# In the cascade's first step, chunk 1 of group 1 between t's and s's turns and h's parts ahead of tile 1's second norm; the second demodulation spread over later attention steps

**Profiler page.** How to read it: one execution, slowest core, us unless ns; L and a number is a source line. 1 busy time by engine, 2 the same in 40 slices (tenths; PEclk the granted TensorE clock), 3 DMA queues, 4 the chain that set the end, 5 groups by cost and what they waited for, 6 DMA issues and landing times.

```text
span 1028.0 us, 18103 instructions
## 1 busy us (share of the span) xinstructions
PE 980.8 (95%) x6546; PEld 782.0 (76%) x6546; DVE 664.8 (65%) x1213; ACT 489.8 (48%) x765; POOL 693.6 (67%) x634
## 2 busy tenths in 40 slices
PE   6988999999999897999999999999999999999995
PEld 4556777776787676788888887888888888888884
DVE  5787777678768767557557558556666656654542
ACT  2678778676767543333334335324324334333331
POOL 4547667585666347768768768777777777777861
PEclk9999999999999999899999999999999999999998
DMA  9544564463422554232233234124124125223220
GB/s 280 206 133 139 192 241 147 155 210 131 149 91 66 165 201 122 88 111 77 82 113 104 78 107 154 64 93 141 64 83 151 65 68 165 65 77 116 77 75 21
DMA packets 58269, 125.10 MB, mean 122 GB/s; under 512 B 7891, under 2 KB 12117, under 8 KB 57156
## 3 DMA queue, kind: packets, MB, share of 16 engines
q1 hardware_dynamic: 46404, 81.98, 23.8%
q0 software_dynamic: 11776, 41.95, 13.2%
HBM read 105.96 MB, written 17.95 MB: 121 GB/s over the span
## 4 chain that ended last, share of the span: by engine, by line
PE 68%; POOL 9%; issue 7%; DVE 7%; ACT 5%; DMA 3%; SPq 1%; POOLq 0%; DVEq 0%; ACTq 0%
PE ps L592 37%; PE ps_y L599 7%; PE ps_k L674 5%; PE ps_o L599 5%; PE tp L604 5%; DMA xb<-in_x_wide 2%; ACT k_diag L1000 2%; PE ps_s L659 1%; PE ps_v L627 1%; POOL om L1695 1%; PE tp L903 1%; PE ps_z L891 1%; POOL kb L1705 1%; DVE mx L1286 1%; ACT at_diag L1000 1%
## 5 line engine op out<-in xcount | busy, mean ns | idle before, releaser
L1751 POOL TENSOR_TENSOR rstd<-var_eps,half 128x1 f32<-128x1 f32 x95 | 54.3, 571 | 110.9 <-DVE var_eps L1526 110.2
L1193 ACT ACTIVATE g_out<-ps 128x512 f32<-128x512 f32 x32 | 19.1, 598 | 172.4 <-PE ps L983 127.2
L1695 POOL TENSOR_TENSOR om<-om,bc 128x512 f32<-128x512 f32 x32 | 41.3, 1291 | 88.7 <-DVE om L1297 88.7
L1000 ACT ACTIVATE at_diag<-at 32x512 f32<-32x512 f32 x128 | 80.4, 628 | 7.7 <-DVE at L1323 6.1
L1000 ACT ACTIVATE k_diag<-kt 32x512 f32<-32x512 f32 x128 | 80.1, 625 | 1.1
L1532 DVE TENSOR_SCALAR shift_n<-mean_var,rstd 128x1 f32<-128x1 f32 x96 | 20.5, 214 | 92.7 <-POOL rstd L1751 90.3
L1682 POOL TENSOR_SCALAR xb<-xb,bias_o 128x512 f32<-128x512 f32 x32 | 52.5, 1641 | 38.2 <-DMA xb<-in_x_wide 38.1
L1132 ACT ACTIVATE h<-h,shift_n,rstd 128x512 f32<-128x512 f32 x32 | 26.1, 817 | 86.0 <-DVE shift_n L1532 86.0
L1512 DVE TENSOR_TENSOR t_lo<-tp,t_hi 128x512 fp32r<-128x512 f32 x64 | 43.8, 684 | 31.1 <-ACT t_hi L1128 31.1
L592 PE MATMUL ps<-wh_high,t_hi 128*128 128x512 f32 x128 | 51.0, 399 | 4.9 <-DVE t_lo L1512 4.9
L674 PE MATMUL ps_k<-wk_hi,xh 128*128 128x512 f32 x128 | 54.9, 429 | 0.7 <-DVE xl L1337 0.7
(11 more groups left out here) (293 smaller groups left out, 3220.8 us busy)
## 6 DMA issues: line engine op xcount, KB each, us to landing
raw<-in_dec_w SPq DMA_DIRECT2D x30, 512.0 KB, 5.5
x_in<-in_x_turned SPq DMA_DIRECT2D x32, 256.0 KB, 5.0
xb<-in_x_wide SPq DMA_DIRECT2D x32, 256.0 KB, 4.7
x_dram<-xb SPq DMA_DIRECT2D x32, 256.0 KB, 3.5
xt<-x_dram SPq DMA_DIRECT2D x8, 1024.0 KB, 8.1
out<-o SPq DMA_DIRECT2D x32, 256.0 KB, 2.0
raw<-in_int_W SPq DMA_DIRECT2D x7, 1024.0 KB, 6.0
id_rows<-in_id_rows SPq DMA_DIRECT2D x32, 64.0 KB
```

Of the source, the lines that this page charges most:

```text
L1000: last = nc.scalar.activation(dst[g, :, q, :], src[g, :, :], ACT.Copy)
L1695: nc.gpsimd.tensor_tensor(om[:, :], om[:, :], bc[:, STYLE_O, t // TB, :], ALU.mult).then_inc(mix_step, 1)
L1751: nc.gpsimd.tensor_tensor(rstd[:, k:k + 1], var_eps[:, k:k + 1], half[:, :], ALU.pow).then_inc(norm_step[k], 1)
```

**Timings so far.**

| what | value |
|---|---|
| median of 3 runs | 1026.63 us (1023.81 to 1026.82) |
| the profiled execution, its span | 1029.73 us, 1028.0 us |
| TensorE (PE) busy, over the span | 980.8 us, 95% |
| VectorE, ScalarE, GpSimd busy | 664.8 us (65%), 489.8 us (48%), 693.6 us (67%) |
| mean granted TensorE clock | 0.987 |
| cascade's first step on TensorE, from tile 1's x3 turn to tile 2's | 396.38 to 418.06 us |
| chunk 1 of group 1 on TensorE | 418.85 to 421.93 us |
| from an h product's first matmul to the next chunk's first, first step | 412.65 to 418.85 us |
| the same in a later step | 474.19 to 477.94 us |
| stretch of attention step 26 on TensorE | 279.92 to 294.22 us |
| the step 28 after it | 304.04 to 312.70 us |

**Computes.**

```python
x = x + L0(x, cond)   # modulated linear, attention between the 16 heads of a token, modulated linear
x = x + L1(x, cond)   # x @ weight + bias; per batch, weight and bias have rank 30: U @ V
x = x + L2(x, cond)   # styles = cond @ (affine_w * gain).T + affine_b
                      # dcoefs = rsqrt(sum((weight * styles)**2) + 1e-8)      "second demodulation"
                      # clip(((x * styles) @ weight.T) * dcoefs + bias, -256, 256)
x = x + L3(x, ids, cond, ...)
# L3: n(x) is a layer norm without gain
#   h = n(n(x) * pw_g[id] + pw_b[id]) * cp_g[id] + cp_b[id]
#   t = n(x) * tm_g[id] + tm_b[id];   s = n(x) * ms_g[id] + ms_b[id]
#   m, n, r = x + (one row per batch)
#   out = n(silu(cat(w0*h, w1*t, w2*m, w3*n, w4*r, w5*s) @ int_W1 + b1) @ int_W2 + b2) * g + be
```

**Patch.** In the cascade's first step (s = 0) TensorE's chunk 1 of group 1 runs between the turns of t and s, and not in step 1. ScalarE and VectorE finish chunk 0 (`layer2_out`, `layer1_end`) earlier in that step to allow it. ScalarE and VectorE make h's parts and wout's parts (`split("out")`) right after wh's split, ahead of the second norm of tile 1; before, wout's split stood at the end of the step. In attention the steps of the second demodulation (row sum, column sum, biases, the power) move one or two steps later, and u's parts are made in two steps.

```diff
@@ order
         yield "refine", 0
-    yield "split", "out"
@@ PE prepare
                 if s == 24:
                     pe.wait_ge(raw_in[1], 16 * 2)
                     table_product(4, 3)
+                if s == 25:
                     pe.wait_ge(u_step, 10)
                     pe.wait_ge(wsq_ready, 1)
                     pe.wait_ge(style_ready, 4)
...
                 if s == 26:
                     pe.wait_ge(raw_in[2], 16 * 2)
                     table_product(5, 4)
+                if s == 28:
                     pe.wait_ge(demod2_step, 2)
                     column_sum().then_inc(demod2_step, 1)
...
@@ PE refine
-                if ahead and k >= 1 and s != 0:
-                    chunk(g, k - 1)
+                if ahead and k >= 1 and s != 1:
+                    chunk(g, k if s == 0 else k - 1)
@@ ACT prepare
-                if s == 25:
+                if s == 26:
                     act.wait_ge(demod2_step, 1)
                     act.wait_ge(u_stored, 16 * RANK)
                     nc.scalar.activation(row_sums[:, :], ps_x[:, :], ACT.Copy).then_inc(demod2_step, 1)
@@ ACT split
                     act.wait_ge(out_raw_in, 16)
-                    act.wait_ge(w_lo_ready, 4)
+                    act.wait_ge(w_lo_ready, 3)
@@ ACT refine
+                if s == 0:
+                    layer2_out(g, k - 1)
                 if has(0):
                     high("t", c, tp[1], l3_done, c)
...
-                if ahead and k >= 1:
+                if ahead and k >= 1 and s != 0:
                     layer2_out(g, k - 1)
...
+                if c == 0:
+                    high("h", 0, tp[0], l3t_done, 1)
+                    split("out")
                 if has(-1):
                     act.wait_ge(h1b_ready, b + 1)
                     normalize(LN2, b, h1[:, :], h1[:, :])
                 if ahead and k == 3:
                     layer2_out(g, 3)
-                if has(0):
+                if has(0) and c > 0:
                     high("h", c, tp[0], l3t_done, c + 1)
@@ DVE prepare
+            def split_u(b):
+                rows = ps_turned[:, :, b * LOW:(b + 1) * LOW]
+                for k in range(3):
+                    nc.vector.tensor_copy(u_parts[:, b, :, k * LOW:(k + 1) * LOW], rows).then_inc(u_step, 1)
+                dve.wait_ge(u_step, 2 + 4 * b + 3)
+                nc.vector.tensor_tensor(u_parts[:, b, :, 3 * LOW:4 * LOW], rows, u_parts[:, b, :, 0:LOW].bitcast(F32),
+                                        ALU.subtract).then_inc(u_step, 1)
...
                 if s == 23:
                     dve.wait_ge(u_step, 2)
-                    for b in range(B):
...
+                    split_u(0)
+                if s == 24:
+                    split_u(1)
...
-                if s == 27:
+                if s == 28:
                     dve.wait_ge(demod2_step, 3)
+                    dve.wait_ge(bias_mm, 1)
                     nc.vector.tensor_scalar(vareps[:, :, :], ps_first, 1e-8, None, ALU.add).then_inc(demod2_step, 1)
-                    dve.wait_ge(bias_mm, 1)
...
-                if s == 28:
+                if s == T + 2:
                     dve.wait_ge(demod2_step, 5)
                     dve.wait_ge(const_ready, 2)
                     nc.vector.tensor_tensor(bias2[:, :, :], bias2[:, :, :], scale2[:, :, :], ALU.mult).then_inc(const_ready, 1)
@@ DVE refine
+                if s == 0:
+                    layer1_end(g, k - 1)
                 if has(-1) and b > 0:
                     first_norm(b)
...
                 if ahead and k >= 1:
-                    layer1_end(g, k - 1)
+                    if s != 0:
+                        layer1_end(g, k - 1)
                     layer2_end(g, k - 1)
...
                 if c == 0:
                     split("h")
+                    low("h", 0, tp[0])
+                    split("out")
                 if b == 0:
                     low_rank(g)
                 if has(-1):
                     dve.wait_ge(h1b_ready, b + 1)
                     moments(LN2, b, h1[:, :])
...
-                if has(0):
+                if has(0) and c > 0:
                     low("h", c, tp[0])
```

**Estimate beforehand.** Waits on VectorE and ScalarE were taken to bound TensorE at the turn into the cascade, TensorE itself attention steps 23 to 28; 4.5 us plus 1.2 us won took 1026.6 to about 1021 us, between 1017 and 1025.5.

**Outcome.** About level: a run takes 0.28% less time than it did.

The median is 1023.36 us (1022.0 to 1025.48) against 1026.82 us (1023.22 to 1028.73), 15 runs each. The ratio is 0.9972 with a 95% interval of 0.9961 to 0.9984: 2.9 us faster, between 1.6 and 4.0 us. The profiled span fell by more, from 1028.0 to 1021.6 us, but 2.1 us of that lie ahead of attention step 1 (its mask matmul starts at 27.77 us instead of 29.89 us), where the change touches nothing; over the eight profiles of this study that start lies anywhere between 27.70 and 29.89 us. So the two traces are compared step by step, not by their ends.

A forecast was written before the change was run, and what follows sets the result against it.

The forecast's parts named there:

- Both terms of the forecast: Cascade's first two steps: 4.5 us won; attention steps 23 to 28: about 1.2 us won.
- The step that failed in attention: Attention steps 24 to 28: spreading step 26's small products removes most of a 1.7 us low-clock loss, about 1.2 us.
- The step that failed in the cascade: Cascade: about 6.5 us won at the first step's end, 2 us given back in the second, 4.5 us net.
- 5.15 us had been counted: Cascade's first step: h's parts made right behind wh's split let h's product start near 407.5 instead of 412.65.
- the losses at half clock that were to be saved: h's product, at clock 0.52, saves some 2.5 us at full clock; behind attention step 26 about 1.7 us is lost.
- two reasons given for what comes back: Cascade's second step, 2 us back: nothing fills g's wait; GpSimd's gathers still set tile 2's first norm and h's turn.
- strongest way to the other side: Later second norm delays GpSimd 2 to 3 us; second step waits at low clock; all gain returned, 1027 us.
- The one-hot was to wait about 1 us: End of cascade's first step: wout's low split delays norm and one-hot, so l3's last matmul waits about 1 us.
- The two moves of the cascade: Cascade's first step: h's early parts start its product sooner; chunk 1, about 3.0 us, fills two waits, costing 0.6 us net.

**Why the prediction was about twice too large.**

The forecast was 1021 us, 5.7 us won: 4.5 us in the cascade and 1.2 us in attention. Measured were 2.9 us (1.6 to 4.0). The main cause of the gain is the cascade: with its edits alone the ratio was 0.9972, that of the whole change. TensorE's waits of 1.50, 0.94 and 4.46 us in the first step went, and waits of 2.02 us there and 2.66 us in the second step came in their place. Both terms of the forecast were too large.

**The step that failed in attention: the moved demodulation was to win 1.2 us.** The reasoning was that small products stood together in attention step 26, ahead of a stretch at half clock, and that spread over steps 24 to 28 most of that loss would go. But the change does not spread what stood together: it leaves one product of table rows in step 26 and moves the other three groups, the column sum and both bias products, some 3 us, as one to step 28. In the profile of the changed kernel the clock fell there instead: step 26 went from 14.30 to 9.78 us and step 28 from 8.66 to 13.20 us, and steps 23 to 28 came to 64.12 us against 63.92 us. In other profiled executions with the same order the clock held, and they came to 62.5 us. Timed by itself the moved demodulation gave a ratio of 0.9996 (0.9984 to 1.0007), 0.4 us instead of 1.2, and no gain is shown; the interval, up to 1.6 us, does not exclude 1.2 us by itself.

**The step that failed in the cascade: 4.5 us was too large.** Timed, the cascade's edits alone won 2.9 us (1.5 to 4.2). In the traces the first two steps fell from 40.8 us (40.1 us in a second profile of the same code) to 36.7 to 37.0 us, 3.1 to 4.1 us. That the first step would win 6.5 us and the second give back 2 us came close, 6.2 and 2.2 us, but in part by luck: h's product started 6.05 us earlier in the step, where 5.15 us had been counted (among other things wh's split took 2.34 us instead of 3.19), and the wait for the one-hot took back 1 us more than counted.

**The losses were read from one long execution.** The trace of the kernel before is of an execution of 1029.73 us; all 63 timed executions of that kernel beside it were shorter, at most 1028.92 us. For 48 of them the mean granted clock is on record, 0.985 to 0.996, and the time goes with it: the 11 at 0.994 or more took 1023.89 us in the median, the 19 at 0.989 or less 1027.55 us. The trace has 0.987. So the losses at half clock that were to be saved, 2.5 us in h's product and 1.7 us behind attention step 26, are probably smaller in the typical execution than in that trace. How much of the shortfall this explains stays open, as no trace of an execution at the higher clocks was kept.

**Of the two reasons given for what comes back, one held.** The first was that nothing fills the wait for g in the second step any longer, and that came: silu stood behind ScalarE's norm and x3 part of the next tile and a table load of 1.28 us, and TensorE waited 2.66 us. The second was that GpSimd's gathers would hold tile 2's first norm and with it the second step's turn of h. They did hold the norm (VectorE waited 2.86 us for GpSimd, whose part of the norm started right behind the last gather, at 416.84 us), but the turn (419.21 us) waited for nothing. What the sum had left out is the clock: it stood at 0.51 from 412 to 418 us, and x3's product took 4.47 us (414.30 to 418.77 us) instead of the 2.86 us of a later step. The loss at half clock that was to be saved in the first step was saved there (0.76 to 1.00 over the step) and returned in the second (1.00 to 0.84). That is the course which the forecast had given as its strongest way to the other side, silu waited for at a low clock; it took back 2.2 us and not everything.

**The one-hot was to wait about 1 us and waited 2.02 us.** The forecast counted wout's low split as standing in front of tile 1's second norm. That norm waited instead for GpSimd's add of h, as it had in the kernel before (1.18 us then, 1.17 us now). Before, one of GpSimd's two instructions for h ran long beside a split of VectorE, the add with 3.22 us beside wh's split; now both did, the product with 2.99 us beside wh's split and the add with 3.21 us beside wout's. With wout's split put back behind the norm the add took 1.29 us. The Trainium skill, page "SBUF — State Buffer", section "SBUF: two separate sides", says that a GpSimd instruction that reads SBUF and a VectorE instruction with two inputs in SBUF take a shared pair of ports exclusively: the one that starts first has it for its whole instruction. The trace agrees: the add starts 0.33 us after the split, which reads two tiles in SBUF, and ends 1.13 us after the split's end, about the time that it takes alone.

**The two moves of the cascade were summed, and they don't add.** In the traces the chunk without the early parts took the two steps to 37.14 us, h's and wout's early parts without the chunk to 36.76 us, both together to 36.73 us. With h's parts early the first step ends with the one-hot, 15.46 us with the chunk in it or without it, and the chunk pays for nothing there; in the second step it either fills the wait for g at half clock or leaves that wait open. And h's early parts pay only together with wout's: without the latter, silu waits for wout's low part, TensorE for 6.83 us, and the two steps take 39.11 us.

**What to carry to other kernels.**

Before summing two moves in one stretch, follow each to the wait that ends last once it is made: here the chunk and the early parts emptied the same waits, and the next one, one-hot and silu, set the end for both. A group of small products that is moved as a whole takes its risk of a lower clock with it. Compare traces by marks of the program's own steps, since the ends of two spans can differ by 2 us from the start alone. And a loss at a lower clock that is read from one execution need not be there in the next: look at the granted clocks of all timed executions before counting it in full.

**What the runs showed of the hardware.**

- The clock of TensorE fell to a half behind 3 us of products with 2 moving columns although TensorE was never idle in the window (13.20 us busy of 13.20), and with the same instructions it did not fall in three of five profiled executions (step 28 took 11.58 us each time). What decides between the two stays open.
- While VectorE ran a split of 2048 columns, GpSimd's 512-column product and add took 2.99 and 3.21 us instead of 1.26 to 1.30 us. In the kernel before, the product started 0.26 us ahead of wh's split and took 1.30 us, and the split took 3.19 us instead of 2.34; the add, which started inside the split, took 3.22 us.
- ScalarE's table load took 1.28 us, and silu started right behind it (412.88 us after 411.59 us); in the kernel before the load was over before silu's input came, and cost nothing. The Trainium skill, page "ScalarE: Activation LUTs", section "What ACT_TABLE_LOAD costs", has the same time for the load, with a drain of the same order on top. This trace shows no gap for a drain: from the end of the activation ahead (411.57 us) to silu's start are 1.31 us, and the measurement decides.
